# Graph layer on one core: ScalarE makes the row statistics, slot placing moves behind the second list, the node table runs beside the lists, block sums come two groups behind

## The diff under test

In the first stage ScalarE makes mean and variance with two accumulating passes over each of the 25 blocks (a copy, then a square with the negative mean as bias; both write into h as scratch), and the standard deviation; the two VectorE functions for them go. VectorE reads the integer `src` itself, with no converted copy. It takes the norms behind list 0 (before: list 2) and places the slots behind list 1 (before: ahead of list 0). Blocks 0 to 24 of the table are spread over lists 2 to 25 and none is left for the end. In the second stage products run two groups ahead of the sums instead of three, and the numbers of the blocks are loaded into registers without a bounds check at run time. Declarations and the last loop of added rows on GpSimd are left out here.

```diff
@@ -56,7 +56,7 @@
     NJ = -(-NG // P)
     NSLOT = 8
     NPART = 2
-    AHEAD = 3
+    AHEAD = 2
 
 
 
...
@@ -196,9 +195,7 @@
         mask_ps = pconst[:, MASK0:MASK0 + T * NCOMBO]
         psS = early.enter_context(nc.psum_tensor("list_sums", [P, 2, 512], f32))
 
-        FIRST_RELU = 3
-
-        LATE = 3
+        FIRST_RELU = 1
 
         def relus_after(i):
             return [b for b in range(NB) if FIRST_RELU + b // 2 == i]
@@ -207,7 +204,7 @@
 
         def turned_after(i):
 
-            return [b for b in range(NB - LATE) if 4 + b * (NL - 4) // (NB - LATE) == i]
+            return [b for b in range(NB) if 2 + b * (NL - 2) // NB == i]
 
         def added_after(i):
 
@@ -321,12 +318,13 @@
                 row(qcol[:, :], [[P, SPLIT]], 0, 1).then_inc(s["consts_made"], 1)
                 row(dump[:, :], [[SPLIT * P, NLP]], DUMP, 0).then_inc(s["consts_made"], 1)
                 row(gnum[:, :], [[P, NJ]], 0, 1).then_inc(s["consts_made"], 1)
+                pool.memset(eps[:, :], 1e-5).then_inc(s["consts_made"], 1)
 
                 row(zeros[:, :].rearrange("p (r f) -> p r f", f=REC)[:, :, 1], [[1, ZCOL // REC]], 0, ZSTEP
                     ).then_inc(s["rows_spread"], 1)
 
 
-                pool.wait_ge(s["consts_made"], 17)
+                pool.wait_ge(s["consts_made"], 18)
                 pool.wait_ge(s["U_scaled"], 6)
                 pool.tensor_tensor(U0[:, 2 * M0 + M1:], U0[:, 2 * M0 + M1:], ident[0:M0, 0:M0], ALU.add
                                    ).then_inc(s["U_ready"], 1)
...
@@ -391,6 +389,22 @@
                                 (U0[:, 2 * M0 + M1:], 1 / np.sqrt(M0)), (U1[:, 0:V], 1 / np.sqrt(M1)),
                                 (U1[:, V:2 * V], 1 / np.sqrt(FAN_M)), (U1[:, 2 * V:], 1 / np.sqrt(M1))):
                     act.activation(part, part, ACT.Copy, scale=float(c)).then_inc(s["U_scaled"], 1)
+
+
+                act.wait_ge(s["nodes_loaded"], 32)
+                for b in range(NB):
+                    act.activation(h_sb[:, b, :], hx_sb[:, b, :], ACT.Copy, accum_out=sums_x[:, 0, b:b + 1]
+                                   ).then_inc(s["means_ready"], 1)
+                act.wait_ge(s["means_ready"], NB)
+                act.activation(nrm[:, 0, :], sums_x[:, 0, :], ACT.Copy, scale=-1.0 / D).then_inc(s["means_ready"], 1)
+                act.wait_ge(s["means_ready"], NB + 1)
+                for b in range(NB):
+                    act.activation(h_sb[:, b, :], hx_sb[:, b, :], ACT.Square, bias=nrm[:, 0, b:b + 1],
+                                   accum_out=sums_x[:, 1, b:b + 1]).then_inc(s["squares_ready"], 1)
+                act.wait_ge(s["squares_ready"], NB)
+                act.wait_ge(s["consts_made"], 18)
+                act.activation(nrm[:, 1, :], sums_x[:, 1, :], ACT.Sqrt, bias=eps[:, 0:1], scale=1.0 / D
+                               ).then_inc(s["std_ready"], 1)
 
                 def copy_turned(b):
                     slot = b % 2
@@ -435,9 +449,6 @@
                     copy_sums(i)
                     if i > 0:
                         stage_list(i - 1)
-                    if i == 1:
-                        act.wait_ge(s["var_ready"], 1)
-                        act.activation(nrm[:, 1, :], nrm[:, 0, :], ACT.Sqrt).then_inc(s["std_ready"], 1)
                     for b in relus_after(i):
                         act.wait_ge(s["norm_ready"], 1)
                         relu(b)
@@ -446,9 +457,6 @@
                             copy_table(b - 1)
                         copy_turned(b)
                 stage_list(NL - 1)
-                for b in range(NB - LATE, NB):
-                    copy_table(b - 1)
-                    copy_turned(b)
                 copy_table(NB - 1)
 
             @block.tensor
@@ -513,9 +521,6 @@
                             multiply_block(b - 1)
                         turn_block(b)
                 turn_list(NL - 1)
-                for b in range(NB - LATE, NB):
-                    multiply_block(b - 1)
-                    turn_block(b)
                 multiply_block(NB - 1)
 
             @block.vector
@@ -532,11 +537,10 @@
                     link(dve.tensor_scalar(dst_ap, tmp, -MAGIC, None, ALU.add))
 
                 dve.wait_ge(s["src_loaded"], 48)
-                link(dve.tensor_copy(src1[:, :], src_i[:, :]))
-                link(dve.tensor_scalar(blk[:, :], src1[:, :], 0.5 / B, 0.25 / B - 0.5, ALU.mult, ALU.add))
+                link(dve.tensor_scalar(blk[:, :], src_i[:, :], 0.5 / B, 0.25 / B - 0.5, ALU.mult, ALU.add))
                 rounded(blk[:, :], t1[:, :])
                 link(dve.tensor_scalar(t1[:, :], blk[:, :], -2.0 * B, 1.0, ALU.mult, ALU.add))
-                link(dve.tensor_tensor(rec[:, :, 0], src1[:, :], t1[:, :], ALU.add))
+                link(dve.tensor_tensor(rec[:, :, 0], src_i[:, :], t1[:, :], ALU.add))
                 dve.wait_ge(s["consts_made"], 10)
 
                 bv = blk[:, :].rearrange("p (h t) -> p h t", t=HT)
@@ -658,33 +662,17 @@
                                           s16[:, cn].unsqueeze(2).broadcast_to([PP, T, NCOMBO]), ALU.is_equal
                                           ).then_inc(s["combos_marked"], 1)
 
-                def statistics():
-                    dve.wait_ge(s["nodes_loaded"], 32)
-                    for b in range(NB):
-                        ins = dve.bn_stats(stats[:, b, :], hx_sb[:, b, :])
-                        n[0] += 1
-                        ins.then_inc(s["v"], 1)
-                    dve.wait_ge(s["v"], n[0])
-                    for b in range(NB):
-                        ins = dve.bn_aggr(mv[:, b, :], stats[:, b, :])
-                        n[0] += 1
-                        ins.then_inc(s["v"], 1)
-                    dve.wait_ge(s["v"], n[0])
-                    dve.tensor_scalar(nrm[:, 0, :], mv[:, :, 1], 1e-5, None, ALU.add).then_inc(s["var_ready"], 1)
-
                 def norms():
                     dve.wait_ge(s["std_ready"], 1)
                     link(dve.reciprocal(nrm[:, 2, :], nrm[:, 1, :]))
-                    dve.scalar_tensor_tensor(nrm[:, 3, :], mv[:, :, 0], -1.0, nrm[:, 2, :], ALU.mult, ALU.mult
-                                             ).then_inc(s["norm_ready"], 1)
+                    dve.tensor_tensor(nrm[:, 3, :], nrm[:, 0, :], nrm[:, 2, :], ALU.mult).then_inc(s["norm_ready"], 1)
                 rank_lists(BOUNDS[0], BOUNDS[1])
                 dve.wait_ge(s["rec_made"], 2)
-                place_windows()
                 for i in range(NL):
                     build_list(i)
                     if i == 1:
-                        statistics()
-                    if i == 2:
+                        place_windows()
+                    if i == 0:
                         norms()
                     for c in range(1, len(BOUNDS) - 1):
                         if i == (BOUNDS[c] - 2) // 2 * 2 - 1:
@@ -873,7 +861,8 @@
                 for g0 in range(0, NG, NSLOT):
                     m = min(NSLOT, NG - g0)
                     at = nc.values_load_multi_w_load_instructions(
-                        gblk_i[0:1, g0:g0 + m], engines=[mybir.EngineType.DVE], min_val=0, max_val=NS - 1)[1]
+                        gblk_i[0:1, g0:g0 + m], engines=[mybir.EngineType.DVE], min_val=0, max_val=NS - 1,
+                        skip_runtime_bounds_check_because="VectorE made it as a count, clamped to NS - 1")[1]
                     for i in range(m):
                         if g0 + i + AHEAD < NG:
                             products(g0 + i + AHEAD)
```

More of the change, by code:

```diff
@@ L106, in gnn_layer @@
             "counts_ready", "prefix_ready", "rec_made", "places_ready",
-            "lists_built", "combos_marked", "products_by_pool_built", "lists_summed", "sums_copied_out", "lists_turned", "lists_staged", "var_ready", "std_ready",
+            "lists_built", "combos_marked", "products_by_pool_built", "lists_summed", "sums_copied_out", "lists_turned", "lists_staged", "means_ready", "squares_ready", "std_ready",
             "norm_ready", "h_ready", "h_stored", "gblk_ready", "gblk_stored", "gblk_loaded", "ranked", "rows_spread",
@@ L120, in gnn_layer @@
         rec = eb("rec", [PP, EC, REC])
-        src1 = eb("src1", [PP, EC])
         blk = eb("blk", [PP, EC])
@@ L176, in gnn_layer @@
         gnum = eb("gnum", [P, NJ])
-        stats = eb("stats", [B, NB, 6])
-        mv = eb("mv", [B, NB, 2])
+        sums_x = eb("sums_x", [B, 2, NB])
+        eps = eb("eps", [B, 1])
         nrm = eb("nrm", [B, 4, NB])
@@ L372, in _ @@
                         add_x(b)
-                for b in range(NB - LATE - 1, NB):
+                for b in range(NB - 1, NB):
                     add_x(b)
```

## The program it belongs to

```python
h = maximum(layernorm(x), 0)                 # over the 160 features, eps 1e-5
x0, x1 = h[:, :64], h[:, 64:].reshape(N, 32, 3)
# message of an edge: linear maps of the node that is read, times the edge's 4 numbers
m0 = (x0[dst] e0) wm000 + (x1[dst] . e1) wm110 ; m1 = x0[dst] e1 wm011 + x1[dst] e0 wm101
msg = merge(m0 + x0[dst] lm0, m1 + x1[dst] lm1)      # with their constant scales
agg = segment_sum(msg, src, N)
# update: every pair of a feature of h and one of agg, summed with wu000, wu011, wu101, wu110
out = x + h + merge(u0 + x0 lu0, u1 + x1 lu1)
```

## Where the time went without the edit

| | |
|---|---|
| time, median of 3 | 1168.41 us (1167.29 to 1170.97) |
| the profiled execution's own time | 1172.23 us |
| its span | 1170.2 us |
| busy over the span: TensorE, VectorE, ScalarE, GpSimd | 1006.7, 956.9, 711.1, 895.0 us |
| second stage's loads issued from | 218.99 us |
| first and last gather issued at | 221.45 and 780.36 us |
| ScalarE, 128x250 from SBUF (line 806) | 495 ns each |
| ScalarE, 125x64 from SBUF (line 983) | 337 ns each |

### Profiler output for the unedited kernel

How to read it: one execution, slowest core, us unless ns; L and a number is a source line. 1 busy time by engine, 2 the same in 40 slices (tenths; PEclk the granted TensorE clock), 3 DMA queues, 4 the chain that set the end, 5 groups by cost and what they waited for, 6 DMA issues and landing times. The chain is left out here.

```text
span 1170.2 us, 24177 instructions
## 1 busy us (share of the span) xinstructions
PE 1006.7 (86%) x7538; PEld 859.1 (73%) x7538; DVE 956.9 (82%) x1672; ACT 711.1 (61%) x1939; POOL 895.0 (76%) x754
## 2 busy tenths in 40 slices
PE   0269989387989898997989898898999999999998
PEld 0269978287989898997988888895666666666665
DVE  8999872276887787777878787876999999999997
ACT  1015422455766566675866666536888888888883
POOL 2048867476777777777777777757999999999996
PEclk9979989599999999999999999996999999999998
DMA  6001151698666666666666666653333333333330
GB/s 158 0 6 49 53 149 52 107 256 231 179 179 178 181 178 181 180 179 182 178 181 179 179 181 179 182 140 75 82 83 86 84 83 83 83 83 83 83 83 9
DMA packets 96176, 148.51 MB, mean 127 GB/s; under 512 B 54281, under 2 KB 71876, under 8 KB 96092
## 3 DMA queue, kind: packets, MB, share of 16 engines
q0 software_dynamic: 29440, 100.86, 31.3%
q1 hardware_dynamic: 66652, 46.62, 18.3%
HBM read 134.42 MB, written 13.01 MB: 126 GB/s over the span
## 5 line engine op out<-in xcount | busy, mean ns | idle before, releaser
L835 PE MATMUL G_part<-Z,O 128*125 128x192 f32 x1736 | 458.7, 346 | 82.8 <-DVE G L868 59.5
L779 POOL DMA_INDIRECT Z<-table,idx x434 | 425.1, 979 | 137.0 <-issue 114.2
L835 PEld LDWEIGHTS G_part<-Z,O 128*125 128x125 f32 x1736 | 264.0, 192 | 90.8 <-ACT O L809 54.5
L836 PE MATMUL G_part<-Z,O 128*125 128x96 f32 x1736 | 313.1, 263 | 0.0
L836 PEld LDWEIGHTS G_part<-Z,O 128*125 128x125 f32 x1736 | 311.1, 192 | 0.0
L806 ACT ACTIVATE O<-node_numbers,rec_all 128x250 f32<-128x250 f32 x434 | 194.5, 495 | 187.5 <-PE G_part L836 187.5
L983 ACT ACTIVATE pairs<-agg,hs 125x64 f32<-125x64 f32 x784 | 201.7, 337 | 0.0
L809 ACT ACTIVATE O<-O,one 128x500 f32<-128x500 f32 x217 | 154.5, 712 | 7.1
L850 DVE TENSOR_TENSOR rv<-Z,rec_all 128x192 f32<-128x192 f32 x217 | 77.1, 355 | 99.3 <-issue 62.8
L1148 POOL TENSOR_TENSOR q<-hs,agg 125x1024 f32<-125x1024 f32 x75 | 142.4, 1927 | 15.9 <-ACT agg L971 13.8
L856 DVE SCALAR_TENSOR_TENSOR Z<-Z,rec_all 128x160 f32<-128x160 f32 x434 | 146.0, 376 | 0.0
(11 more groups left out here) (166 smaller groups left out, 1356.1 us busy)
## 6 DMA issues: line engine op xcount, KB each, us to landing
hb<-h0t_dram SPq DMA_DIRECT2D x50, 500.0 KB, 6.0
Z<-table,idx POOLq DMA_INDIRECT x434, 3.5
table<-tab SPq DMA_DIRECT2D x25, 154.0 KB
hx_sb<-in_x SPq DMA_DIRECT2D x1, 1750.0 KB
h_dram<-h_sb SPq DMA_DIRECT2D x1, 1750.0 KB
hs<-h_dram SPq DMA_DIRECT2D x25, 70.0 KB
out<-res SPq DMA_DIRECT2D x25, 70.0 KB
rec_dram<-zeros SPq DMA_DIRECT2D x1, 1302.0 KB, 7.2
```

The lines of the kernel that those rows point to most:

```text
L779: pool.indirect_dma_start(Z[:, slot, j, 0:TW], None, table, bass.IndirectOffsetOnAxis(ap=idx[:, t:t + 1], axis=0)).then_inc(gathered[slot] ...
L835: pe.matmul(to, of, Z[:, slot, j, 0:GW], start=j == 0, stop=False)
L836: last = pe.matmul(to[:, M0:D], of, Z[:, slot, j, TW:ZW], start=False, stop=j == GT - 1)
```

## Measured

The kernel now needs 1.4% less time.

The changed kernel took 1153.65 us, median of 4 runs (1148.25 to 1155.16), against 1169.69 us for the kernel before (1167.29 to 1171.43): ratio 0.9861, 95% interval 0.9825 to 0.9898, some 16 us faster. The forecast was 1156 us, between 1147 and 1165.

What follows compares the result with a forecast made beforehand. VectorE paces the first stage until about list 4, then TensorE; back-to-back gathers set the second. First stage about 10 us and second 2 us shorter: 1168.4 - 10 - 2 = 1156 us, range 1147 to 1165.

Steps and rivals of the forecast that it cites:

- VectorE's statistics, 7.66 us, leave its queue: First stage, ahead of list 2: the statistics at 53.08 to 60.74 us go from VectorE's queue, 7.66 us.
- VectorE waits about 6 us for ScalarE's deviation: First stage, norms behind list 0: ScalarE's deviation ready at 43 to 48 us, so VectorE waits 3 to 8, taken as 6.
- The converted copy is worth 1 us: First stage, VectorE: the 1.83 us cast goes, but its readers now read integers, so 1 us is counted.
- List 2 begins about 3 us earlier: First stage: list 2 could start 8.7 us earlier; the 6 us wait for ScalarE leaves a head start of about 3.
- placing the slots only changes position ahead of list 2: First stage, VectorE: placing the slots still comes ahead of list 2, so moving it adds nothing to the 8.7 us.
- TensorE's pace of 5.13 us a list, and blocks from list 2 on: First stage: each list beside a table block takes 5.13 us; blocks begin at list 2 instead of 4, none left over.
- 2.4 us for the extra block and some 10 for the wait behind the big store of h: End of first stage: added to 23 lists at 5.13 us, giving 198 and the last table copy near 203.
- Sums one group closer behind save 2.2 us at the end: Second stage: two groups ahead instead of three lets the last sum come one TensorE turn, 2.2 us, sooner.
- Dropping the bounds check buys nothing: Second stage: VectorE's pause every eighth group hides behind gathers of 1.29 us each, so no gain per group.
- The way to the slower side: First stage: ScalarE's accumulating passes cost about 0.9 us each, 45 in all; some 20 us later, 1176 us; slower 0.05.

## Review

### Why the prediction was right, and where its steps missed

The forecast was 1156 us; 1153.65 us were measured. The main cause of the gain is the first stage: with all of its changes and nothing of the second stage the kernel took 0.9869 of the time before, 15.4 us less, and its first gather came 13.1 us earlier. About half of that is VectorE's shorter queue: with the table blocks where they were, the changes to statistics, norms, placing and the integer read alone gave 0.9940, 7.0 us, and a first gather 6.5 us earlier. The other half is where the blocks now run: the norms are ready after list 0, so blocks can go beside lists 2 and 3, where TensorE otherwise waits for VectorE, and none is left behind the lists. With one line changed in the kernel that has the whole first stage, so that the blocks begin at list 4 and three lists carry two, the ratio is 0.9963 and 11 us are lost again. Spreading the blocks over lists 4 to 25 in the kernel before gains nothing: 1.0021.

- **VectorE's statistics, 7.66 us, leave its queue: right.** With norms and placing moved, `src` read as integers and the table where it was, that gave the 7.0 us just named.
- **VectorE waits about 6 us for ScalarE's deviation: wrong.** It waited 0.23 us. I took 20 to 25 us for the 50 passes, and they took 18.7; the profile shows 0.32 us for a copy pass of 160 columns and 0.41 for a square, the next one starting as soon, with the 0.19 us read of the accumulator under it. They ran from 20.61 to 39.37, and the deviation stood at 40.99 instead of 43 to 48. ScalarE: Activation LUTs of the Trainium skill (What ACT_TABLE_LOAD costs) gives 186 ns plus 0.833 ns a column, some 93 ns more with a pointer operand, and 1283 ns for a table load: by that an estimate of 0.32 and 0.41 us for 160 columns. The trace agrees: 0.32, 0.41 to 0.43 and 1.28 us.
- **The converted copy is worth 1 us: too much.** The first operation on the integers took 1.99 us where the copy had taken 1.83, and what follows it began 0.4 us earlier.
- **List 2 begins about 3 us earlier: too little, with a term left out.** It began 5.30 us earlier (55.44 against 60.74), as the wait above did not come. The term left out is in "placing the slots only changes position ahead of list 2": the norms changed theirs as well. They stood behind list 2 and now stand ahead of it, and cost 2.67 us there (41.02 to 43.69). Without them the head start would have been 8.0 us, not 8.7.
- **TensorE's pace of 5.13 us a list, and blocks from list 2 on: right, and the heart of it.** The lists kept 5.13 us. I put the last table copy 10 us earlier and took the next stage to follow it as before; it came 13.4 us earlier, the second stage's first gather 11.0.
- **2.4 us for the extra block and some 10 for the wait behind the big store of h: right only in sum.** From list 2 to list 3 it took 10.61 us instead of 5.13, so 5.5 us more; part of that is a low granted clock, as list 3's sum took 5.74 us where 3.66 is usual. Behind the store two lists took 9.48 and 6.96 us, so 6.2 us more. Together 11.7, where 12.4 were forecast.
- **Left out: TensorE's clock beside the blocks.** List 4's sum takes 5.30 to 6.74 us behind a wait of 3.2 to 5.9 us for VectorE in the six profiled runs with no block there, and 3.66 us in the two where blocks fill the wait.
- **Sums one group closer behind save 2.2 us at the end: right, but not all of it.** From the last gather to the third stage the trace shows 2.25 us less. Alone this step measured 5.6 us (0.9952). Beside the tail it shortens the one long wait of GpSimd for a free slot, from 2.80 to 0.94 us, and the stretch of gathers by 1.5 us. I had taken that stretch as one with no wait in it that this step could touch. The trace so accounts for 3.7 of the 5.6 us, and the interval (3.4 to 7.7 us) holds that.
- **Dropping the bounds check buys nothing: right.** Alone: 0.9993 (0.9975 to 1.0010). VectorE's pauses of 62.8 us came back as waits for gathers, up from 36.0 to 91.6 us, since GpSimd issues one gather every 1.29 us either way. Beside products two groups ahead it may gain a little: the stretch of gathers took 555.9 us with both and 557.4 with two groups ahead alone. That is one trace each, and no run separates it.
- **The way to the slower side**, ScalarE passes of 0.9 us, did not come about: they took 0.32 and 0.41 us.

The number is in part luck. Too long a wait for ScalarE and the forgotten norms cancelled in part, and so did the terms for the extra block and the big store. The forecast gain was 12 us and the measured one 16: the profiled runs show 11.0 us in the first stage, where 10 were forecast, and 5.3 in the second, where 2 were.

The parts do not multiply: the first-stage changes alone (0.9869) and the two-groups step alone (0.9952) would give 0.9822, and the whole change measured 0.9861 (0.9825 to 0.9898). The profiled runs show where the second stage's gain went. From the first gather to the third stage it took 565.4 us with the whole change and 571.7 with the first-stage changes alone, 6.3 us less. But with the same code the first stage took 2.2 us longer (first gather at 210.5 instead of 208.3) and the third stage 3.1 us longer (377.4 instead of 374.3). So some 3 us of the 15.4 are likely a fast third stage. In the first stage TensorE's granted clock differed: from 60 to 90 us it was 0.80 in the profiled run of the whole change and 0.93 in that of the first-stage changes alone. The rows, time and TensorE's busy us, then the granted clock, the DMA share and GB/s; the whole change:

```profile
60.00:90.00 30.00, 28.10 (x181) 0.80 0.11 30
```

the first-stage changes alone:

```profile
60.00:90.00 30.00, 28.10 (x208) 0.93 0.14 38
```

These are single traces, and what makes the third stage differ stays open. So does what the last list's scatter costs at the end of the first stage, and whether the blocks beside lists 2 and 3 are free because of TensorE's idle time or because of its clock.

### What to carry to other kernels

Before work is moved beside other work, find the steps in which the engine that will do it waits: beside lists 2 and 3, where TensorE waited, the blocks cost 0 to 2 us in all; a second block beside a later list cost some 3 us or more, and gained nothing there over the place behind the lists. An early small result (here the norms) can be worth more by what it lets start than by what its own work costs. And removing a pause of an engine that feeds on a slower one gains nothing: look at what it would wait for next.

### What the runs showed of the hardware

A small VectorE operation can stand still for a whole GpSimd operation. In the kernel after, L668 multiplies 125x25 elements and shows 2.40 us, 41.37 to 43.77, while GpSimd's L354 runs from 40.87 to 43.72. In the kernel before a scalar operation on 121x96 elements does the same; its timeline, VectorE and GpSimd:

```profile
34.82 0.21 DVE L587 TENSOR_SCALAR win<-place 121x96 f32<-121x96 f32 x1
...
141.50 2.98 POOL L356 TENSOR_TENSOR work<-marks,rec 121x1536 f32<-121x1536 f32 x1
...
141.86 2.69 DVE L587 TENSOR_SCALAR win<-place 121x96 f32<-121x96 f32 x1
```

The same line takes 0.21 us with GpSimd idle and 2.69 us, to the end of GpSimd's product, beside it. SBUF — State Buffer of the Trainium skill (SBUF: two separate sides) says that VectorE and GpSimd share a port pair under an exclusive lock, that VectorE takes it in a two-port mode or, against a GpSimd operation that reads SBUF, with two inputs in SBUF, and that whichever starts second blocks for the whole instruction. Both rows agree: each began after GpSimd's product and ended within 0.1 us of its end. The reciprocal at 41.02, which reads one input and was begun while GpSimd's product ran, kept to its 0.32 us.

TensorE's granted clock was low behind waits. List 4's sum took 6.18 us behind a wait of 3.72 us for VectorE (mean granted clock 0.66 from 70 to 80 us) and 3.66 us where table blocks had filled the wait (1.00). And it differs from trace to trace with the same code: from 70 to 80 us it was 0.74 with the whole change and 1.00 with the first-stage changes alone.

Single traces scatter with unchanged code. The first gather came at 221.45, 221.2 and 224.64 us in three traces with the same first stage, and the unchanged third stage took between 374.3 and 378.1 us over the profiled runs. The stretch of gathers hardly does: 558.3 to 559.8 us in the six traces with products three groups ahead, so the 557.4 and 555.9 of the two with two groups ahead stand clear of it.
